# Convolution of k and v on half blocks, with the grids in DRAM by half of a head

## What was changed

The matrix of one head's convolution at one shift in x has the two halves of the block (dx = 0 and 1). For k and v, a partition now holds one of 64 rows of *half* a block (8 positions x 8 channels), and the 128 partitions hold that half twice, the second time shifted by one grid column. The four terms of k and v are then two with 128 output columns and two with 64 (`HALVES`), where there were four with 128. For that the grids lie in DRAM as [kind, half of the positions, head, 64 rows]; the grids of k and v of a head are loaded by two transfers of 64 partitions x 2 halves, the second from one element further on; and the two buffers of a kind become one buffer with both halves, so that the loads of k and v for the next head but one wait for the split of the next head. The kernels of k and v halve in size in SBUF. q is computed as before, its grids loaded by two transfers. The first stage stores a grid by 16 transfers, one for each position, two per step of the next one, where one transfer of 128 x 16 rows did it. The order of splits of a head is v, k, q on ScalarE, and VectorE splits k one step earlier. The convolved q is stored by two transfers a head, not eight, to [half of the heads, channel, position, image], and read by two transfers with 1,024 contiguous bytes where it was one with 2,048. The waits and semaphore counts follow.

```diff
--- before.py
+++ after.py
...
-                def store_grid(b, T):
-                    wait_grid(sp, b, T * NCH + NCH - 2)
-                    wait_grid(sp, b, T * NCH + NCH - 1)
+                def store_grid(b, T, positions=range(POS)):
+                    if positions[0] == 0:
+                        wait_grid(sp, b, T * NCH + NCH - 2)
+                        wait_grid(sp, b, T * NCH + NCH - 1)
                     place = (T % 2) * 2 + T // 2 if T < 4 else T
-                    sp.dma_start(dview(K.grids, place * (128 * POS * NB * GRID) + b * GRID,
-                                       (POS * NB * GRID, 128), (NB * GRID, POS), (1, GRID)),
-                                 view(G[T % 3], 0, (GRID, POS), (1, GRID))).then_inc(g_stored[T % 3].sem, 16)
+                    for pos in positions:
+                        up = (BLK - 1 - pos // BLK) * BLK + pos % BLK
+
+                        sp.dma_start(dview(K.grids, ((place // 2 * 2 + up // 8) * HEADS + place % 2 * 16) * (64 * NB * GRID)
+                                           + up % 8 * (D * NB * GRID) + b * GRID,
+                                           (64 * NB * GRID, 16), (NB * GRID, D), (1, GRID)),
...
-                        if i % NCH == NCH - 1:
-                            store_grid(b, i // NCH)
-                    for T in range(3, 6):
+                        if i >= NCH:
+                            store_grid(b, i // NCH - 1, (2 * (i % NCH), 2 * (i % NCH) + 1))
+                    for T in range(2, 6):
...
+    HALVES = ((0, 0, 2, 0, 128), (1, 1, 0, 0, 128), (1, 0, 4, 0, 64), (0, 1, 0, 64, 64))
...
-        P = [{k: sb(f"P{k}{i}", [128, NB, GRID], f32) for k in KIND} for i in range(2)]
-        W5 = [{k: sb(f"W5{k}{i}", [128, 2 * TW], f16) for k in KIND} for i in range(2)]
+        P = {k: sb(f"P{k}", [128, 2, NB * GRID], f32) for k in KIND}
+        W5 = [{k: sb(f"W5{k}{i}", [128, 2 * TW if k == "q" else TW], f16) for k in KIND} for i in range(2)]
...
-        p_in = [{k: signal(f"p_in_{k}{i}", 1, 16) for k in KIND} for i in range(2)]
+        p_in = {k: signal(f"p_in_{k}", 2, 16) for k in "kv"}
+        q_in = [signal(f"q_in{i}", 2, 16) for i in range(2)]
...
-        q_stored = [signal(f"q_stored{i}", NB, 16) for i in range(2)]
+        q_stored = [signal(f"q_stored{i}", 2, 16) for i in range(2)]
...
         def rows_of_blocks(kind, odd, i, part):
 
-            half, dx = i // 2, i % 2
-            return view(X[odd][kind], ((half * 4 * 2 + part) * 2 + dx) * SHIFTED,
+            half, which = i // 2, i % 2
+            return view(X[odd][kind], ((half * 4 * 2 + part) * 2 + which) * SHIFTED,
                         (4 * SHIFTED, 4), (BLOCKS, GW), (1, BLOCKS))
 
         def grid_rows(kind, odd, i):
-            half, dx = i // 2, i % 2
-            return view(P[odd][kind], half * 4 * GRID + dx, (GRID, 4), (GW, GW), (1, BLOCKS))
+
+            half, which = i // 2, i % 2
+            at = odd * NB * GRID + which if kind == "q" else which * NB * GRID
+            return view(P[kind], at + half * 4 * GRID, (GRID, 4), (GW, GW), (1, BLOCKS))
+
+        def wait_grids(e, kind, odd, use, h):
+            if kind == "q":
+                e.wait_ge(q_in[odd].sem, q_in[odd].at(use, 1))
+            else:
+                e.wait_ge(p_in[kind].sem, p_in[kind].at(h, 1))
 
...
                 def load_kernels(odd, h, kind, again=True):
                     if again:
                         sp.wait_ge(full[kind].sem, full[kind].at(h - 2, PAIRS - 1))
+                    at = (KIND[kind] * HEADS + h) * (32 * 2 * EROW)
                     for a in range(BLK):
-                        sp.dma_start(W5[odd][kind][a * 32:(a + 1) * 32, :],
-                                     dview(K.kern5, (KIND[kind] * HEADS + h) * (32 * 2 * EROW) + (BLK - 1 - a) * 4 * D,
-                                           (2 * EROW, 32), (EHALF, 4), (1, TW // 2))).then_inc(w_in[odd][kind].sem, 16)
-
-                def load_grids(odd, h, kind, again=True):
+
+                        if kind == "q":
+                            src = dview(K.kern5, at + a * 4 * D, (2 * EROW, 32), (EHALF, 4), (1, TW // 2))
+                        else:
+                            src = dview(K.kern5, at + (1 - a // 2) * EHALF + (2 + a % 2) * 4 * D,
+                                        (2 * EROW, 32), (EROW, 2), (1, TW // 2))
+                        sp.dma_start(W5[odd][kind][a * 32:(a + 1) * 32, :], src).then_inc(w_in[odd][kind].sem, 16)
+
+                def grid_at(kind, h):
+                    return (KIND[kind] * 2 * HEADS + h) * (64 * NB * GRID)
+
+                def load_q(odd, h, again=True):
                     if again:
-                        sp.wait_ge(split[kind].sem, split[kind].at(h - 2, 3))
-                    sp.dma_start(P[odd][kind][:], dview(K.grids, (KIND[kind] * HEADS + h) * (D * POS * NB * GRID),
-                                                        (NB * GRID, POS), (POS * NB * GRID, D), (1, NB * GRID)))\
-                        .then_inc(p_in[odd][kind].sem, 16)
-
-                def store(odd, h):
-                    for b in range(NB):
-                        if b % 2 == 0:
-                            sp.wait_ge(done["q"].sem, done["q"].at(h, b // 2))
-                        sp.dma_start(dview(K.qconv, h * (D * POS * 2 * NBLK) + b * (2 * 128 * POS * 2 * NBLK),
-                                           (2 * NBLK, POS), (POS * 2 * NBLK, D), (1, 2 * NBLK)),
-                                     view(Q16[odd], b * 2 * NBLK, (1, 2 * NBLK))).then_inc(q_stored[odd].sem, 16)
+                        sp.wait_ge(split["q"].sem, split["q"].at(h - 2, 3))
+                    for low in range(2):
+                        sp.dma_start(P["q"][low * 64:(low + 1) * 64, odd, :],
+                                     dview(K.grids, grid_at("q", h) + low * (HEADS * 64 * NB * GRID),
+                                           (NB * GRID, 64), (1, NB * GRID))).then_inc(q_in[odd].sem, 16)
+
+                def load_halves(kind, h, again=True):
+                    if again:
+                        sp.wait_ge(split[kind].sem, split[kind].at(h - 1, 3))
+                    for dx in range(2):
+                        n = NB * GRID - dx
+                        sp.dma_start(P[kind][dx * 64:(dx + 1) * 64, :, 0:n],
+                                     dview(K.grids, grid_at(kind, h) + dx,
+                                           (NB * GRID, 64), (HEADS * 64 * NB * GRID, 2), (1, n))).then_inc(p_in[kind].sem, 16)
+
+                def store(odd, h, half):
+                    sp.wait_ge(done["q"].sem, done["q"].at(h, 2 * half + 1))
+                    sp.dma_start(dview(K.qconv, h * (D * POS * NB * 2 * NBLK) + half * (NB // 2 * 2 * NBLK),
+                                       (NB * 2 * NBLK, POS), (POS * NB * 2 * NBLK, D), (1, NB // 2 * 2 * NBLK)),
+                                 view(Q16[odd], half * (NB // 2 * 2 * NBLK), (1, NB // 2 * 2 * NBLK)))\
+                        .then_inc(q_stored[odd].sem, 16)
 
                 def body(sp, odd, h, following=True, further=True):
                     if following:
                         for kind in KIND:
                             load_kernels(1 - odd, h + 1, kind)
                     if further:
-                        for kind in KIND:
-                            load_grids(odd, h + 2, kind)
-                    store(odd, h)
+                        load_q(odd, h + 2)
+                    if further:
+                        load_halves("v", h + 2)
+                    store(odd, h, 0)
+                    if further:
+                        load_halves("k", h + 2)
+                    store(odd, h, 1)
 
                 for kind in KIND:
-                    load_grids(0, 0, kind, again=False)
+                    if kind == "q":
+                        load_q(0, 0, again=False)
+                    else:
+                        load_halves(kind, 0, again=False)
                     load_kernels(0, 0, kind, again=False)
-                for kind in KIND:
-                    load_grids(1, 1, kind, again=False)
+                load_q(1, 1, again=False)
+                load_halves("k", 1)
+                load_halves("v", 1)
                 with sp.Fori(0, HEADS // ROUND - 1) as r:
                     for i in range(ROUND):
...
             @block.scalar
             def _(act):
-                def rows_high(kind, odd, use, former):
-                    act.wait_ge(p_in[odd][kind].sem, p_in[odd][kind].at(use, 0))
+                def rows_high(kind, odd, use, h, former):
+                    wait_grids(act, kind, odd, use, h)
                     act.wait_ge(full[kind].sem, full[kind].at(former, PAIRS - 1))
                     for i in range(4):
                         act.activation(rows_of_blocks(kind, odd, i, 0), grid_rows(kind, odd, i), ACT.Copy)\
...
-                            rows_high("vqk"[m], 1 - odd, hp + odd, h - 1)
```

(66 more changed lines are left out.)

## What the kernel has to compute

```python
def _L0_conv_ref(x, w_qkv, w_dw, w_pw, w_proj):           # DIM = 8, HEADS = 32, SCALE = 5
    B, C, H, W = x.shape
    td = HEADS * DIM
    qkv = _conv2d(x, w_qkv)
    agg = _conv2d(qkv, w_dw, groups=3 * td, pad=SCALE // 2)
    agg = _conv2d(agg, w_pw, groups=3 * HEADS)
    ms = jnp.concatenate([qkv, agg], axis=1)
    ms = ms.reshape(B, -1, 3 * DIM, H * W).transpose(0, 1, 3, 2)
    q, k, v = jnp.split(ms, 3, axis=-1)
    q = jax.nn.relu(q)
    k = jax.nn.relu(k)
    v = jnp.pad(v, ((0, 0), (0, 0), (0, 0), (0, 1)), constant_values=1.0)
    kv = jnp.einsum('bgnd,bgne->bgde', k, v)
    out = jnp.einsum('bgnd,bgde->bgne', q, kv)
    out = out[..., :-1] / (out[..., -1:] + EPS)
    out = out.transpose(0, 1, 3, 2).reshape(B, -1, H, W)
    return _conv2d(out, w_proj)

def _L1_conv_ref(x, weight, bias):                        # quant_gemm rounds to float16
    ...
    out = quant_gemm(a2, w2.T) + bias[None, :]            # 3 x 3 convolution, 256 to 256 channels
    ...

# x is (8, 256, 64, 64) float32, _gn a group norm with 32 groups
x = x + _L0_conv_ref(_gn(x), L0_conv_w_qkv, L0_conv_w_dw, L0_conv_w_pw, L0_conv_w_proj)
x = x + _L1_conv_ref(_gn(x), L1_conv_weight, L1_conv_bias)
return x
```

## Where the time went without the edit

| | |
|---|---|
| time, median of 3 runs (lowest to highest) | 3234.88 us (3229.91 to 3242.64) |
| profiled execution: its own time, its span | 3240.34 us, 3238.5 us |
| TensorE (PE) busy | 3032.7 us, 94% |
| weight load (PEld) busy | 2068.9 us, 64% |
| VectorE (DVE) busy | 1938.8 us, 60% |
| ScalarE (ACT) busy | 1397.0 us, 43% |
| GpSimd (POOL) busy | 1227.8 us, 38% |
| moved by DMA | 504.95 MB, 156 GB/s over the span, 54.4% of 16 engines' span |
| matmuls of the convolution of k and v | first at 1241.5 us, last at 2361.2 us |

### Its profile

One profiled execution on the slowest core, in us unless ns is written; L12 is line 12 of the kernel. 1 busy time (PEld: TensorE's weight loads), 2 busy tenths in 40 slices (PEclk: granted clock), 3 DMA queues, 4 the chain that ended last, 5 costly groups with the idle time before them and its releaser, 6 DMA issues. The chain is left out here.

```text
span 3238.5 us, 72707 instructions
## 1 busy us (share of the span) xinstructions
PE 3032.7 (94%) x28192; PEld 2068.9 (64%) x28192; DVE 1938.8 (60%) x3459; ACT 1397.0 (43%) x2097; POOL 1227.8 (38%) x850
## 2 busy tenths in 40 slices
PE   3999999989999996999999999999977999999999
PEld 1566665656556665888888888888853555555454
DVE  7665665757666553445445445445457788777773
ACT  2636454454636344555555555555412222222220
POOL 4133131404133115554454454454434443544430
PEclk9999999999999998999999999999978999999999
DMA  5574756666474548676676576676343433443331
GB/s 201 173 253 139 216 172 187 187 179 188 146 246 130 179 160 199 153 169 149 153 166 154 143 168 157 154 167 154 95 129 104 132 117 114 145 134 125 115 113 72
DMA packets 310029, 504.95 MB, mean 156 GB/s; under 512 B 20528, under 2 KB 203952, under 8 KB 297392
## 3 DMA queue, kind: packets, MB, share of 16 engines
q1 hardware_dynamic: 309680, 500.09, 54.4%
HBM read 277.06 MB, written 222.95 MB: 154 GB/s over the span
## 5 line engine op out<-in xcount | busy, mean ns | idle before, releaser
L1715 PE MATMUL bank<-o_XQ,o_w 128*128 128x512 f16 x2304 | 517.0, 383 | 4.0 <-POOL o_XQ L1352 4.0
L994 POOL TENSOR_TENSOR c_Xv<-c_Pv,c_Xv 128x1088 f16<-128x1088 f32 x128 | 275.7, 2187 | 540.6 <-ACT c_Xv L1012 540.6
L1715 PEld LDWEIGHTS bank<-o_XQ,o_w 128*128 128x128 f16 x2304 | 225.1, 98 | 273.2 <-issue 8.9
L116 PE MATMUL bank<-c_W5k,c_Xk 128*128 128x128 f16 x2048 | 353.5, 220 | 22.4 <-DVE c_Xk L1049 18.1
L116 PE MATMUL bank<-c_W5v,c_Xv 128*128 128x128 f16 x2048 | 351.1, 219 | 3.3 <-issue 3.3
L117 PE MATMUL bank<-c_W5k,c_Xk 128*128 128x128 f16 x2048 | 353.4, 220 | 0.0
L118 PE MATMUL bank<-c_W5k,c_Xk 128*128 128x128 f16 x2048 | 353.4, 220 | 0.0
L117 PE MATMUL bank<-c_W5v,c_Xv 128*128 128x128 f16 x2048 | 351.1, 219 | 0.0
L118 PE MATMUL bank<-c_W5v,c_Xv 128*128 128x128 f16 x2048 | 351.1, 219 | 0.0
L116 PE MATMUL bank<-d_XH,d_wqh 128*128 128x512 f16 x768 | 294.4, 383 | 31.9 <-DVE d_XL L523 12.0
L117 PE MATMUL bank<-d_XH,d_wql 128*128 128x512 f16 x768 | 294.1, 383 | 0.0
(11 more groups left out here) (180 smaller groups left out, 8119.1 us busy)
## 6 DMA issues: line engine op xcount, KB each, us to landing
grids<-d_G SPq DMA_DIRECT2D x48, 2312.0 KB, 11.4
c_Pk<-grids SPq DMA_DIRECT2D x32, 1156.0 KB, 8.1
c_Pv<-grids SPq DMA_DIRECT2D x32, 1156.0 KB, 13.4
c_Pq<-grids SPq DMA_DIRECT2D x32, 1156.0 KB, 17.5
d_X<-xp SPq DMA_DIRECT2D x32, 1024.0 KB, 13.5
d_XR<-xp SPq DMA_DIRECT2D x64, 512.0 KB, 4.2
x1a<-d_XR SPq DMA_DIRECT2D x64, 512.0 KB, 5.9
qconv<-c_Q SPq DMA_DIRECT2D x256, 128.0 KB, 6.5
```

The lines of the kernel that those rows point to most:

```text
L116: nc.tensor.matmul(out, wh, mh, start=start, stop=False)
L994: pool.tensor_tensor(rows_of_blocks(kind, odd, i, 1), grid_rows(kind, odd, i), rows_of_blocks(kind, odd, i, 0), ALU.subtract).then_inc(spl ...
L1715: ins = nc.tensor.matmul(ps(("c", i))[:], w1[:, tap * 2 + kt, mt * 128:(mt + 1) * 128], view(XQ[par], kt * PADW * PADW + (8 * n + tap // 3 ...
```

## Expected

The prediction took TensorE to bound the convolution before and DMA after the change; -80 us there, +20 at the start and +5 in the first stage sum to -55, 3180 us. It predicted 3175 us, 3085 to 3270.

## Timing with the edit

New time over old: 1.027, so slower.

| | before | after |
|---|---|---|
| time, median (lowest to highest) | 3237.72 us (3229.91 to 3242.64) | 3324.05 us (3317.71 to 3331.29) |
| span of the profiled execution | 3238.5 us | 3315.9 us |
| first and last matmul of k in the second stage | 1241.5, 2361.1 us | 1277.1, 2436.8 us |
| TensorE busy, granted clock over the span | 3032.7 us, 0.976 | 2930.1 us, 0.957 |
| moved by DMA | 504.95 MB | 572.56 MB |

The ratio is 1.027 (95% interval 1.0239 to 1.0301): 2.7% slower. TensorE is busy 103 us less, and the program takes 86 us longer. By the spans of the two profiled executions (77 us apart), 35.6 us are added before the second stage starts, 40 us in it (1119.6 to 1159.7 us), and 2 us behind it.

The account below looks back on a forecast made before the run.

Parts of the forecast that it names:

- the pace of 31.8 us a head: Convolution stage: DMA, not TensorE, sets the pace with 7.5 MB a head; some 80 us gained, not 169.
- 5 us for the first stage: First stage: 16 stores take 12 us of the queue instead of one issue, mostly hidden over the steps; 5 us added.
- Narrower matmuls save 5.3 us of TensorE a head: Convolution of k and v: 192 matmuls of 64 columns save 0.0275 us each; 169 us from 32 heads.
- The forecast of 3095 us: Strongest way to more gain: new loads run nearer 260 GB/s and TensorE stays the limit; no chance of its own.
- second estimate: Convolution stage: two grid loads land about 6 us apart, 1.18 MB at 190 to 210 GB/s; up to 34 us a head.
- first estimate: Convolution stage: 151 GB/s at a share of 0.63 is 240 GB/s when full; 7.5 MB take 31 us a head.
- Single buffers for k and v at the start: 20 us: Start of convolution: head 1 loads only after head 0 is split, head 0 awaits 2.4 MB more; about 20 us added.
- The end on the other side: Convolution: shifted loads at most 190 GB/s, each waiting for the previous head's split; 35 us a head or more, 3280 us; slower 0.16.

## Afterwards

### Why the prediction was wrong

The forecast was 3175 us (3085 to 3270), faster with 0.74; it is 3324 us, 2.7% slower than before. Two steps failed in the convolution stage: the pace of 31.8 us a head, taken from the DMA engines' rate, and the sharing of VectorE and GpSimd, which had no term at all. The main cause is what the runs showed in their place: 99 us could have been gained there and 40 us were lost, for two reasons. The loads of the second, shifted copy of the grids of k and v raise the time that a head keeps the DMA engines busy from 24 to 34 us, above the 30 us that its matmuls need, and beside the full engines TensorE waits for the next piece of its program, 78 us in 1000. And VectorE now splits k while GpSimd splits q, which takes its split from 1.28 to 2.18 us in the mean and stops TensorE in most heads. With both undone (the shifted copy loaded for one image of eight, the old order of splits) the kernel took 3182 us; with only the loads as in the change 3295 us, with only the order 3265 us, with both 3324 us. A third step, 5 us for the first stage, was too small by some 25 us.

Point by point:

- *Narrower matmuls save 5.3 us of TensorE a head, 34.3 to 29.0 us.* Right. Matmuls of 64 columns start 0.030 us apart (0.027 forecast), and with the loads cut and GpSimd's split of q cut to one row of 17 most heads are 29.4 us apart, where they were 34.5 us. The forecast of 3095 us for a kernel at TensorE's pace was out of reach all the same: that run took 3159 us.
- *The DMA engines, not TensorE, set the pace, at 31.8 us a head.* Half right: the engines became full (0.94), but nothing waited for their loads of grids, and the size was wrong. Most heads of the kernel after are 33.4 us apart. 7.5 MB were divided by 240 GB/s, a rate made from the share and the GB/s of a stage with other traffic. The kernel after moves 214 GB/s at a share of 0.94, 228 GB/s when full, and the added loads alone cost 34.1 - 24.0 = 10.1 us for 2.1 MB, 208 GB/s. The forecast's second estimate, from two grid loads one behind the other, had this rate (190 to 210 GB/s), but not the sum: 7.5 MB at it take 36 to 40 us, not "up to 34". And the forecast then took a value near the first estimate.
- *What runs late is the grids.* That was implied, and it isn't so. Past the first heads ScalarE, which takes them first, never waited for a grid. TensorE waited, 78 us in 1000, at matmuls that wait for no semaphore. The instruction queue brings the program in pieces of 16.4 KB, and each of the 27 longer pauses of the kernel after between 1420 and 2280 us ended 1.2 to 1.9 us after such a piece had landed, as did all 47 with the old order of splits. What TensorE waited for is thus shown; that the pieces come late because the DMA engines are full is a conclusion from the runs with less traffic, since no trace shows when a piece was asked for. The Trainium skill, "Runtime: NRT & Kernel Launch", section "Instruction fetch mechanics", says that an engine's instructions come in blocks of 16 KiB by a DMA queue of the sequencer, at a cost that is mostly hidden. The size agrees with the trace (1.59 MB in 97 packets); that it is hidden holds less here the fuller the DMA engines are: with the old order of splits the nameless waits between 1420 and 2280 us are 34 us with the traffic cut and 102 us with full traffic.
- *Nothing on VectorE's and GpSimd's sharing.* The step that was missing altogether. The change moves VectorE's two pairs of splits forward by one pair of images and GpSimd's split of q back by one, so that they meet. Two splits of k can take 5.87 us instead of 2.6, the low part of k for the last pair comes late, TensorE stops for 2.2 us and then runs at half its clock, 0.11 us for 128 columns. With the loads cut, GpSimd's split of q reduced to one row of 17 brings the split of k to 1.286 us in the median and the kernel from 3265 us to 3159 us; the old order of splits in its place brings it to 3182 us. The Trainium skill, "SBUF — State Buffer", section "Who interferes with whom", says that a VectorE instruction with two SBUF inputs and a GpSimd instruction that reads SBUF exclude each other, since both need the shared port. The trace agrees: single splits went from 1.28 us to as much as 3.27 us, and GpSimd's from 2.19 to 3.25 us.
- *Single buffers for k and v at the start: 20 us.* Right: from the first matmul of k of the first head to that of the second 69.9 us pass, where it was 48.7 us.
- *The first stage: 5 us.* 29.6 us: the second stage starts 35.6 us later, about 6 of them for the longer first load. Storing each grid by 16 transfers, to the old places in DRAM, moves the start by 8.1 us. The other 21 us are not isolated; no run tried the new places of the grids alone. The trace gives a hint: to the new places an issue of a store takes 0.55 us of the queue in the median, not 0.33 us, the loads of x stand in the same queue, and TensorE waits 22.5 us behind them, 3.8 us with the old places.
- *The end on the other side: 35 us a head, 3280 us.* What came nearest had been written down as the strongest rival: a head takes 36.2 us in the mean, the first one included, about 33.4 us in the steady stretches and 38 to 47 us around the jump back of the loop. Its mechanism was half right: the shifted loads run slowly (208 GB/s, not 190 or less), but none was waited for past the first heads. Slower had been given 0.16.

### What to carry to other kernels

When a change trades matmul time for traffic, compare for one step of the loop the time that the DMA engines are busy with the time of the engine that sets the pace, take the rate from transfers of the same kind, and expect a cost where the two come near each other. When it moves an instruction in the order of one engine, look which engine now works beside it: VectorE with two SBUF inputs and GpSimd on SBUF slowed each other here, VectorE's split from 1.28 to 2.18 us in the mean. A stop that the profile puts down to nothing, at the same instruction in every round, may be a wait for the program itself: compare its end with the packets of the instruction queue, and look how full the DMA engines are.

### What the runs showed of the hardware

Added bytes cost the DMA engines very different times. Stores of 4,096 contiguous bytes a partition took the share from 0.66 to 0.99 for 118 GB/s more, which is 358 GB/s at full share; the shifted loads of 9,244 bytes took 208 GB/s. Whether that is the direction, the size or the start 4 bytes off was not separated. And full DMA engines (0.99, 275 GB/s) leave a TensorE that starts a matmul of 128 columns every 0.055 us all but undisturbed, at 0.5%.

TensorE's program comes in pieces of 16.4 KB. In every run that was looked at for it, a pause of TensorE without a semaphore ended 1.2 to 2.0 us after such a piece had landed (47 of 47, 27 of 27, 22 of 22 with three stores added), so a trace can tell these pauses from others.
